# A perceiver block on one core: the last feed-forward placed inside the scan of the next pair

### What is the reference?

```python
x = x + _L1_attn_ref(_layernorm(x), ln_w, ..., out_proj_w)   # Mamba-2, sequences of 32 tokens
x = x + _L1_ffn_ref(_layernorm(x), w_gate, w_up, w_down)

def _L1_ffn_ref(x, w_gate, w_up, w_down):                    # DIM 256, HIDDEN 768
    gate = jnp.einsum('bsd,hd->bsh', x, w_gate / 127)
    up = jnp.einsum('bsd,hd->bsh', x, w_up / 127)
    h = jax.nn.silu(gate) * up
    return jnp.einsum('bsh,dh->bsd', h, w_down / 127)
```

### What does the change do?

The feed-forward of pair p - 1 is issued inside the scan pass of pair p on all engines; the first pass has none, and the last pair's feed-forward follows the last pass. The feed-forward now owns banks 6 (gate) and 7 (up, then down); dt moves to bank 0, the scores G and the output projection to bank 3. ScalarE evacuates both gate (as tanh of half the gate, and as a scaled copy) and up; VectorE forms (tanh + 1) * gate * up from SBUF in two instructions instead of one, and the factor 0.5 goes into the last scaling. VectorE's order in the scan changes too: the statistics and the layernorm of the next pair come behind both gated outputs. The feed-forward's buffers move to a region that no longer overlaps the scan's. The names of steps, GpSimd's order and blank lines are left out below.

```diff
...
         xn5 = [a4(D) for _ in range(2)]
-        a5, _ = region(work0)
-        xnT5, sg5, h5 = a5(2, PW), a5(6, PW), a5(6, PW)
+        a5, at5f = region(ctx0)
+        xnT5, th5, sg5, h5 = a5(2, PW), a5(6, PW), a5(6, PW), a5(6, PW)
+        assert at5f[0] <= w0
...
             act.sem_inc(AC4.sem, AC4.round())
-            with act.Fori(0, NPAIR) as p:
+            act.sem_inc(AC5.sem, AC5.round())
+            act.sem_inc(AT5.sem, AT5.round())
+            def ffn_gate(q, n):
+                chunks = slice(2 * n, 2 * n + 2)
+                act.wait_ge(*PE5.after(f"g{n}", q))
+                wait_alone(act, *VE5.after(f"h{n}", q - 1))
+                nc.scalar.activation(th5[:, chunks, :], view(bank[6], "p (c t) -> p c t", c=2), ACT.Tanh, scale=0.5 / 127.0)\
+                    .then_inc(AC5.done(f"tanh{n}"), 1)
+                nc.scalar.mul(view(sg5[:, chunks, :], "p c t -> p (c t)"), bank[6], 1.0 / 127.0).then_inc(AC5.done(f"gate{n}"), 1)
+            def ffn_up(q, n):
+                act.wait_ge(*PE5.after(f"u{n}", q))
+                nc.scalar.copy(view(h5[:, 2 * n:2 * n + 2, :], "p c t -> p (c t)"), bank[7]).then_inc(AC5.done(f"up{n}"), 1)
+            def scan_scalar(p, prev):
...
                         .then_inc(AC4.done(f"tanh{n}"), 1)
-                tanh(2)
+                if prev is not None:
+                    xnT_evac(PT5, AT5, xnT5, bank[6], "xnT", "tr", prev)
...
                 nc.scalar.activation(flat_dec, flat_dec, ACT.Exp, scale=-1.0).then_inc(AC4.done("decay"), 1)
+                tanh(2)
...
                     nc.scalar.activation(zt[i], bank[4 + i], ACT.Tanh, scale=0.5).then_inc(AC4.done(f"z_tanh{i}"), 1)
+                if prev is not None:
+                    ffn_gate(prev, 0)
                 tanh(0)
+                if prev is not None:
+                    ffn_up(prev, 0)
                 tanh(1)
+                if prev is not None:
+                    ffn_gate(prev, 1)
+                    ffn_up(prev, 1)
...
                     nc.scalar.copy(xs4[i], bank[1 + i]).then_inc(AC4.done(f"xs_evac{i}"), 1)
+                if prev is not None:
+                    ffn_gate(prev, 2)
+                    ffn_up(prev, 2)
...
                     nc.scalar.copy(view(yT4[j], "p a b -> p (a b)"), bank[1 + j]).then_inc(AC4.done(f"yT_evac{j}"), 1)
-            act.sem_inc(AC5.sem, AC5.round())
-            act.sem_inc(AT5.sem, AT5.round())
-            def ffn_scalar(p, nxt):
-                for n in range(3):
-                    act.wait_ge(*PE5.after(f"g{n}", p))
-                    nc.scalar.activation(sg5[:, 2 * n:2 * n + 2, :], view(bank[n], "p (c t) -> p c t", c=2), ACT.Silu, scale=1.0 / 127.0)\
-                        .then_inc(AC5.done(f"silu{n}"), 1)
-                if nxt is not None:
-                    xnT_evac(PT5, AT5, xnT5, bank[6], "xnT", "tr", nxt)
-            xnT_evac(PT5, AT5, xnT5, bank[6], "xnT", "tr", 0)
-            with act.Fori(0, NPAIR - 1) as p:
-                ffn_scalar(p, p + 1)
-            ffn_scalar(NPAIR - 1, None)
+            scan_scalar(0, None)
+            with act.Fori(1, NPAIR) as p:
+                scan_scalar(p, p - 1)
+            xnT_evac(PT5, AT5, xnT5, bank[6], "xnT", "tr", NPAIR - 1)
+            for n in range(3):
+                ffn_gate(NPAIR - 1, n)
+                ffn_up(NPAIR - 1, n)
...
             dve.sem_inc(VN5.sem, VN5.round())
-            def norm_ffn(p):
-                wait_alone(dve, *PT5.after("tr", p - 1))
-                layer_norm_vector(dve, VN5, GN5, "ln", p, tiles_of(p), lambda j: xn5[j], 1e-5)
-            def scan_vector(p, nxt):
+            def stats_ffn(q):
+                norm_stats(dve, VN5, "ln", q, tiles_of(q), 1e-5)
+            def apply_ffn(q):
+                wait_alone(dve, *PT5.after("tr", q - 1))
+                norm_apply(dve, VN5, GN5, "ln", q, tiles_of(q), lambda j: xn5[j])
+            def ffn_hidden(q, n):
+                chunks = slice(2 * n, 2 * n + 2)
+                dve.wait_ge(*AC5.after(f"up{n}", q))
+                nc.vector.scalar_tensor_tensor(sg5[:, chunks, :], th5[:, chunks, :], 1.0, sg5[:, chunks, :], ALU.add, ALU.mult)\
+                    .then_inc(VE5.done(f"silu{n}"), 1)
+                dve.wait_ge(*VE5.after(f"silu{n}", q))
+                nc.vector.tensor_tensor(h5[:, chunks, :], h5[:, chunks, :], sg5[:, chunks, :], ALU.mult).then_inc(VE5.done(f"h{n}"), 1)
+            def ffn_add(q):
+                dve.wait_ge(*PE5.after("down1", q))
+                xpair = x[:, bass.ds(q * 2, 2), :]
+                nc.vector.scalar_tensor_tensor(xpair, view(bank[7], "p (a b) -> p a b", b=D), 0.5 / 127.0 ** 2, xpair,
+                                               ALU.mult, ALU.add).then_inc(VE5.done("x"), 1)
+            def scan_vector(p, nxt, prev):
+                if prev is not None:
+                    stats_ffn(prev)
                 dve.wait_ge(*PE4.after("dt", p))
-                nc.vector.tensor_tensor(dts["d"], view(bank[6][:, 0:2 * HM], "p (a b) -> p a b", b=HM),
+                nc.vector.tensor_tensor(dts["d"], view(bank[0][:, 0:2 * HM], "p (a b) -> p a b", b=HM),
...
                 nc.vector.tensor_scalar_max(dts["m"], dts["d"], 0.0).then_inc(VE4.done("dt_pos"), 1)
+                if prev is not None:
+                    apply_ffn(prev)
...
                 decayed_scores(0)
-                z_silu(0)
-                z_silu(1)
-                for j in range(2):
+                for j in range(2):
+                    z_silu(j)
...
                 decayed_scores(1)
+                if prev is not None:
+                    ffn_hidden(prev, 0)
+                    ffn_hidden(prev, 1)
+                gated_output(0)
+                if prev is not None:
+                    ffn_hidden(prev, 2)
+                gated_output(1)
...
                     norm4_stats(nxt)
-                gated_output(0)
-                if nxt is not None:
-                    norm4_apply(nxt)
-                else:
-                    norm_ffn(0)
-                gated_output(1)
...
                 if nxt is not None:
+                    norm4_apply(nxt)
                     residual4(nxt)
+                if prev is not None:
+                    ffn_add(prev)
                 dve.wait_ge(*GP4.after("rms", p))
-                for j in range(2):
-                    dve.wait_ge(*PE4.after(f"out{j}", p))
-                    nc.vector.scalar_tensor_tensor(x[:, p * 2 + j, :], bank[6 + j][:, 0:D], rms[:, j:j + 1], x[:, p * 2 + j, :],
+                dve.wait_ge(*PE4.after("out1", p))
+                for j in range(2):
+                    nc.vector.scalar_tensor_tensor(x[:, p * 2 + j, :], bank[3][:, j * D:(j + 1) * D], rms[:, j:j + 1], x[:, p * 2 + j, :],
...
                 dve.wait_ge(*VE4.after("x1", p))
-            with dve.Fori(0, NPAIR - 1) as p:
-                scan_vector(p, p + 1)
-            scan_vector(NPAIR - 1, None)
-            def ffn_vector(p, nxt):
-                if nxt is not None:
-                    norm_ffn(nxt)
-                for n in range(3):
-                    dve.wait_ge(*AC5.after(f"silu{n}", p))
-                    dve.wait_ge(*PE5.after(f"u{n}", p))
-                    nc.vector.tensor_tensor(h5[:, 2 * n:2 * n + 2, :], sg5[:, 2 * n:2 * n + 2, :], view(bank[3 + n], "p (c t) -> p c t", c=2),
-                                            ALU.mult).then_inc(VE5.done(f"h{n}"), 1)
-                dve.wait_ge(*PE5.after("down", p))
-                xpair = x[:, bass.ds(p * 2, 2), :]
-                nc.vector.scalar_tensor_tensor(xpair, view(bank[7], "p (a b) -> p a b", b=D), 1.0 / 127.0 ** 2, xpair,
-                                               ALU.mult, ALU.add).then_inc(VE5.done("x"), 1)
-            with dve.Fori(0, NPAIR - 1) as p:
-                ffn_vector(p, p + 1)
-            ffn_vector(NPAIR - 1, None)
+            scan_vector(0, 1, None)
+            with dve.Fori(1, NPAIR - 1) as p:
+                scan_vector(p, p + 1, p - 1)
+            scan_vector(NPAIR - 1, None, NPAIR - 2)
+            stats_ffn(NPAIR - 1)
+            apply_ffn(NPAIR - 1)
+            for n in range(3):
+                ffn_hidden(NPAIR - 1, n)
+            ffn_add(NPAIR - 1)
...
             ZC, XC, DTC = 0, DIN, 2 * DIN + 2 * NST
-            with pe.Fori(0, NPAIR) as p:
+            def ffn_up(q, n):
+                for w, o, tag in ((f_g, 6, "g"), (f_u, 7, "u")):
+                    if n:
+                        pe.wait_ge(*AC5.after(("gate" if tag == "g" else "up") + str(n - 1), q))
+                    else:
+                        wait_alone(pe, *(AT5.after("xnT", q) if tag == "g" else VE5.after("x", q - 1)))
+                    for c in (2 * n, 2 * n + 1):
+                        for k in range(2):
+                            last = mm(bank[o][:, (c % 2) * PW:(c % 2 + 1) * PW], w[:, k, c * P:(c + 1) * P], xnT5[:, k, :], k == 0, k == 1)
+                    last.then_inc(PE5.done(f"{tag}{n}"), 1)
```

(82 more changed lines are left out.)

### What does the profiler show before the change?

How to read it: one execution, slowest core, us unless ns; L and a number is a source line. 1 busy time by engine, 2 the same in 40 slices (tenths; PEclk the granted TensorE clock), 3 DMA queues, 4 the chain that set the end, 5 groups by cost and what they waited for, 6 DMA issues and landing times.

```text
span 728.0 us, 11293 instructions
## 1 busy us (share of the span) xinstructions
PE 628.2 (86%) x3488; PEld 487.2 (67%) x3488; DVE 368.9 (51%) x1019; ACT 221.8 (30%) x532; POOL 62.5 (9%) x79
## 2 busy tenths in 40 slices
PE   4687877889899999689989899899778786969998
PEld 3354544455789888568678677687557565657886
DVE  2347676454312112358268278277395958672221
ACT  1151524424111110144334333243144343422210
POOL 0001010103110001400000011000010101020000
PEclk9688999989999999799999999999887787969999
DMA  9936099831289880443303303300000000000000
GB/s 242 289 97 172 13 277 385 271 112 37 79 294 315 300 301 31 149 143 110 109 0 108 108 0 108 108 1 1 0 1 0 0 0 0 0 0 1 14 14 29
DMA packets 53992, 76.88 MB, mean 106 GB/s; under 512 B 5413, under 2 KB 42630, under 8 KB 53966
## 3 DMA queue, kind: packets, MB, share of 16 engines
q1 hardware_dynamic: 52430, 72.37, 31.9%
q0 software_dynamic: 1536, 4.20, 1.6%
HBM read 68.39 MB, written 8.16 MB: 105 GB/s over the span
## 4 chain that ended last, share of the span: by engine, by line
PE 60%; issue 17%; DVE 13%; POOL 3%; DMA 3%; ACT 2%; DVEq 0%; POOLq 0%; SPq 0%; ACTq 0%
PE ps L1448 54%; DVE big L1330 3%; PE ps L1753 2%; DMA big<-expert_in 2%; PE ps L1770 2%; PE ps L1461 1%; POOL big L448 1%; POOL big L624 1%; POOL expert_in L609 1%; DVE big L1238 1%; DVE big L435 1%; DVE big L1382 1%; PE ps L1849 1%; DVE big L1336 1%; DMA big<-in_consts 1%
## 5 line engine op out<-in xcount | busy, mean ns | idle before, releaser
L1448 PE MATMUL ps<-big 128*128 128x256 f32 (+16 forms) x2992 | 577.7, 375 | 44.4 <-DVE big L1400 7.9
L1448 PEld LDWEIGHTS ps<-big 128*128 128x128 f32 (+7 forms) x2992 | 427.4, 187 | 159.5 <-issue 66.7
L815 ACT ACTIVATE big<-ps,big 128x257 f32<-128x257 f32 x64 | 30.5, 477 | 76.8 <-DVE big L1262 43.7
L1147 DVE TENSOR_TENSOR big<-big,ps 128x512 f32<-128x512 f32 x16 | 11.0, 688 | 66.3 <-ACT big L780 66.3
L1461 PE MATMUL ps<-big 128*128 128x128 f32 x80 | 16.4, 341 | 29.4 <-DVE big L435 21.9
L448 POOL TENSOR_TENSOR big<-big 128x2 f32<-128x2 f32 x20 | 14.4, 718 | 315.0 <-DVE big L428 310.1
L1257 DVE TENSOR_REDUCE big<-ps 128x1 f32<-128x257 f32 x64 | 27.1, 423 | 21.5 <-PE ps L1448 21.5
L1461 PEld LDWEIGHTS ps<-big 128*128 128x128 f32 x80 | 11.1, 168 | 35.9 <-DVE big L435 18.6
L679 ACT COPY big<-ps 128x512 f32<-128x512 f32 x20 | 11.7, 586 | 72.3 <-PE ps L1461 72.3
L1330 DVE SCALAR_TENSOR_TENSOR big<-big 128x256 f32<-128x256 f32 x72 | 29.2, 478 | 0.5 <-ACT big L848 0.5
L1271 DVE SCALAR_TENSOR_TENSOR big<-big,ps 128x192 f32<-128x192 f32 x64 | 26.5, 414 | 4.5 <-PE ps L1448 3.8
(11 more groups left out here) (173 smaller groups left out, 490.2 us busy)
## 6 DMA issues: line engine op xcount, KB each, us to landing
big<-in_e_gu SPq DMA_DIRECT2D x16, 1024.0 KB, 7.4
big<-in_ctx_N SPq DMA_DIRECT2D x16, 768.0 KB
big<-in_ctx_T SPq DMA_DIRECT2D x16, 514.0 KB
big<-in_e_dn SPq DMA_DIRECT2D x16, 512.0 KB, 8.7
big<-in_ctx_T SPq DMA_DIRECT2D x16, 257.0 KB
big<-in_ctx_last SPq DMA_DIRECT2D x8, 384.0 KB
expert_in<-big SPq DMA_DIRECT2D x1, 2944.0 KB, 19.3
big<-expert_in SPq DMA_DIRECT2D x16, 128.0 KB, 6.4
```

The source lines that it names most:

```text
L815: nc.scalar.activation(pr3[s % 4], bank[s % 2][:, 0:KEYS], ACT.Exp, bias=nmx3[:, s % 4:s % 4 + 1], accum_out=sm3[:, s % 4:s % 4 + 1]).then ...
L1448: return nc.tensor.matmul(o, l, r, start=first, stop=last)
```

### How long did it take before?

| What | Value |
| --- | --- |
| Median of 3 runs | 730.23 us |
| Profiled execution, its span | 729.72 us, 728.0 us |
| Mean granted TensorE clock | 0.925 |
| PE (TensorE matmul) busy | 628.2 us (86%) |
| DVE (VectorE) busy | 368.9 us (51%) |
| ACT (ScalarE) busy | 221.8 us (30%) |
| POOL (GpSimd) busy | 62.5 us (9%) |
| PE share of the chain that ended last | 60% |

### Did it help?

New time over old: 0.9705, so faster.

The changed kernel takes 709.57 us (median of 4 runs, 705.95 to 713.01) against 729.60 us on the same chip (median of 4). The ratio is 0.9705, with a 95% interval of 0.9671 to 0.9738: faster by 20 us. The profiled execution took 709.52 us with a span of 707.8 us; the mean granted clock rose from 0.925 to 0.940.

The account below looks back on a forecast made before the run. TensorE was taken to set the end in the scan and feed-forward. Three merged passes save 28 us, about 5 and 2 us are given back, net 21 us: 730 becomes 709 us, range 698 to 721.

Parts of the forecast that it names:

- Cost of a pair: One scan pass plus one feed-forward: 50.8 us now, 41.5 us when merged, if the busier TensorE keeps the full clock.
- The prediction's floor: Merged scan pass and feed-forward: 38.0 us a pair, about 21.4 us scan matmuls at full clock plus 16.6 us feed-forward.
- the three waits that it added to the floor: Merged pass: 1.2 us for evacuated input, about 0.5 us for steps, about 1.5 us before the first output transposes.
- the scan's steps (dt): Merged pass: a TensorE wait of about 0.5 us for the steps, which the feed-forward's norm now delays.
- its three passes: Three of four scan passes take in feed-forward work; together they save 28 us.
- The extra work of VectorE and ScalarE: Merged pass: some 6 us more on each of the two engines, fitting beside TensorE.
- estimate for the half clock: Scan pass before the change: half clock costs 6 us, 3.5 in y, 1 in transposes, 1.5 in the output projection.
- Given back: Last pair: norm no longer prefetched, about 5 us exposed; last feed-forward starts at a lower clock, about 2 us.
- in-order queues: Merged passes: feed-forward matmuls ahead delay the scan's chain, passes take 51 us, total 737 us; slower by over 1% 0.03.

### Why was the prediction right?

**Direction and size.** 709 us were predicted, with a range of 698 to 721; 709.57 us were measured. The main cause is the placement: the feed-forward's matmuls stand one group at a time in TensorE's waits of the scan, which fills the waits and keeps the clock up. With the feed-forward put back behind the scan and all else of the change kept, the kernel took 738.69 us, 29 us more, and its passes were the old ones of 34.15 us. That the total came within 1 us is in part luck: errors of 1 to 2 us in single terms, given below, cancel.

**Cost of a pair (one scan pass and one feed-forward): forecast 50.8 us apart and 41.5 us merged.** Apart, in the kernel with the feed-forward put back, it measured 34.15 + 16.62 = 50.8 us; merged 39.94, 41.63 and 41.54 us, 41.0 us in the mean. The prediction's floor, 38.0 us of matmul work at full clock, measured 37.44 us: TensorE's busy time in the one pass at clock 1.00. Of the three waits that it added to the floor, two came as sized (1.11 for 1.2 us for the evacuated input, 1.45 for 1.5 us before the first output transposes); the third, 0.5 us for the scan's steps (dt), did not open. Floor and waits as written add up to 41.2 us and not 41.5, so its three passes should have saved 28.8 us and not 28. The extra work of VectorE and ScalarE, forecast at some 6 us each a pass and beside TensorE, measured 6.4 and 5.2 us.

**How the saving splits.** Of the 9.8 us a pass, about 4.5 are waits filled (TensorE idle 2.6 us instead of 7.1) and 5.3 the clock (the same matmuls keep TensorE busy 38.5 us instead of 43.75). That the clock has a price of its own was run alone: with the feed-forward behind the scan and 14 matmuls a pass that nobody reads set into the waits, two of the four passes took 31.8 us instead of 34.15, one 33.4, and the total fell by 9.5 us. In a pass of 31.8 us TensorE was busy 29.36 us; less about 6.2 us for the filling (14 of some 0.44 us) that leaves 23.2 us for work that took 27.45 us without it. The prediction's estimate for the half clock, 6 us a pass, fits the merged pass at full clock (43.75 - 37.44 = 6.3 us); its premise that the clock then stays full held in one pass of three. In the other two it fell to 0.50 for 3 to 4 us, once behind the 1.11 us wait and once from the 1.45 us wait on, which cost 1.6 us in each of the two; the wait that did not open and the shorter floor paid for part of that.

The Trainium skill, page "TensorE: Matmul & The Clock Gate", section "HAM oscillation — how this bites in real kernels", describes a matmul kernel that waits for data in every tile, falls to half rate each time and pays the return each time. The traces agree with this pattern: 0.50 behind the waits of 2.92 and 1.98 us in every pass of 34.15 us, 1.00 throughout one merged pass of three. The waits here are shorter than those the page gives for its kernel, and here they are for VectorE.

**Given back: 7 us forecast, 7.6 us measured.** The prediction set 5 us for the last pair's exposed norm and 2 us for a lower clock at its start. The last feed-forward took 23.91 us instead of 16.35: its norm is exposed (a wait of 3.59 us, then 0.77 and 0.68 us for evacuations, together 5.0 us), and its granted clock is 0.87 instead of 1.00.

**Not foreseen.** The first pass, which holds no feed-forward, took 38.33 us instead of 36.19. The same first pass took 36.77 us in the kernel with the feed-forward put back and 36.97 us in the one with its matmuls in one block, so 0.6 to 0.8 us may go with VectorE's new order. The rest goes with a lower clock: TensorE was busy 33.23 us at a granted clock of 0.65 here, and 30.2 and 30.5 us at 0.72 in those two kernels. Why the clock was lower is open. The 2.1 us outweigh the 1.6 us by which the three passes saved more than the 28 us forecast.

**The way it could have failed was real.** The prediction named in-order queues as the way to a slower kernel: feed-forward matmuls ahead of the scan's own would delay its chain while the remaining waits still halved the clock, with passes of 51 us. With the three gate and up groups in one block instead of three, the passes took 47.2 to 47.6 us and the kernel 729.07 us, level with the one before. So the overlap was worth nothing in the wrong place: VectorE then idled 8.63 us for a small product (the scores G) queued behind some 10 us of matmuls, its chain went on only after them, and the waits and the half clock came back.

### What carries over to other kernels?

Independent work belongs in the waits of the engine that sets the end, in pieces, with each piece behind the instruction that feeds the other engine's next step; the same work as one block ahead of such an instruction gave back all 20 us here. Where TensorE's waits come with a granted clock of 0.50 behind them, price both: about half of what a merged pass saved (5.3 of 9.8 us) was the clock, which the busy share alone does not show. Check what the moved stage loses at its end: the last unit has no neighbour to hide behind, 7.6 us here.

### What did the runs show of the hardware that was not expected?

- Fourteen matmuls a scan pass whose results nobody reads made the kernel with the feed-forward behind the scan 9.5 us faster (738.69 to 729.20 us). No useful work moved; the granted clock of the second pass rose from 0.80 to 0.95.
- The clock's dips were not the same from pass to pass of one loop. In the changed kernel's second merged pass it fell to 0.50 about 2 us behind a wait of 1.11 us, and the 32 records took 8.04 us; in the other two merged passes the same records behind the same wait took 6.36 and 6.35 us at full clock.
- VectorE's products were slower beside GpSimd. Timelines of the two engines in the second merged pass of the changed kernel:

```profile
618.15 1.22 DVE L1425 TENSOR_TENSOR big<-big 128x1024 f32<-128x1024 f32 x1
...
623.19 2.06 DVE L1425 TENSOR_TENSOR big<-big 128x1024 f32<-128x1024 f32 x1
```

```profile
621.16 3.00 POOL L653 TENSOR_TENSOR big<-big 128x512 f32<-128x512 f32 x2 [20.03 <-ACT big L896]
```

The product that forms the decayed scores M (L1425) takes 1.22 us alone and 2.06 us when it starts while GpSimd still multiplies x by D (until 624.16). That multiplication takes 3.00 us instead of the 2.49 of the kernel before, where it ran beside another VectorE product of two SBUF inputs (L1400), which took 0.75 to 1.53 us there. The Trainium skill, page "GPSIMD Engine Reference", section "8. Key points", says that GpSimd shares its SBUF interfaces with VectorE and that instructions with two SBUF inputs contend; M reads two, and the trace agrees. What this adds to the 1.45 us wait behind it was not run.
